# Conditional convolution and adapter layer: 14 filler products, copies of V ahead of turns, five turns of the third group and the whole first scan on VectorE

## The edit

The filler products go from 18 to 14. ScalarE copies V of group 1 ahead of the last three turns of group 0, and the turns of group 3 for heads 0 to 4 are made on VectorE by `some_turns`, while ScalarE makes heads 5 to 7. The kernel rows of groups 0 and 1 are made in the two halves of `psY` instead of `psV`, with a wait for them ahead of the direct products. `copy_u(1)` goes ahead of `copy_v(2)`, `sines(3)` ahead of the first two `k_rows`, and `sines(4)` ahead of `copy_u(3)`. In the first scan, VectorE does the exchange at all blocks: the three swaps of blocks 4 to 6 leave ScalarE. `powers(3)` goes ahead of the two lambda products, and the load of x of group 5 goes behind the windows 4 to 7.

```diff
@@ -40,7 +40,7 @@
 SLOTS = 32
 NT = B // 2
 
-WARM = 18
+WARM = 14
 WARM_GAP = 3
 WARM_TILE = 2
 PI = 3.141592653589793
@@ -261,7 +261,7 @@
         SLOT = (None, 0, 1, 2, 3, 0, 1, 2)
         UNIT_OF = (None, 0, 0, 1, 1, 2, 2, 3)
         PB = (4, 1, 0, 2, 3, 4, 1, 0)
-        SWAP_FROM = (4, 1, 1, ND)
+        SWAP_FROM = (ND, 1, 1, ND)
         SCAN = range(1, ND - 1)
 
         def step_ops(k, d):
@@ -303,7 +303,7 @@
         YQ = G // 2
 
         def k_bank(q):
-            return psV[:, k_at[q] % 2, 0:2 * Q]
+            return psY[:, 1 - q, 0:2 * Q] if q < 2 else psV[:, k_at[q] % 2, 0:2 * Q]
 
         def states(q):
             return st[:, SLOT[q] * G:SLOT[q] * G + G, :, :]
@@ -371,9 +371,9 @@
             store_row(2)
             load_toep(1)
             load_toep(2)
-            load_x(5)
             for i in range(4, HD):
                 load_window(i)
+            load_x(5)
             load_x(6)
             load_x(7)
             store_row(3)
@@ -479,7 +479,8 @@
 
                 pe.wait_ge(pows_ready, gen_at[q] + 1)
                 pe.wait_ge(coef_ready, 4)
-                pe.wait_ge(v_ready, (v - ND_DIR) * 2 + 2)
+                if q > 1:
+                    pe.wait_ge(v_ready, (v - ND_DIR) * 2 + 2)
                 if k_at[q] > 1:
                     pe.wait_ge(krow_ready, k_at[q] * 3 - 3)
                 for c in range(G):
@@ -489,11 +490,10 @@
                                    pows[PB[q]][:, c, 0:Q], start=True, stop=True)
                 mm.then_inc(k_made, 1)
 
-            def make_k_direct(q, v):
+            def make_k_direct(q):
 
                 pe.wait_ge(pows_ready, gen_at[q] + 1)
                 pe.wait_ge(lag_ready, 1)
-                pe.wait_ge(v_ready, (v - ND_DIR) * 2 + 2)
                 if k_at[q] > 1:
                     pe.wait_ge(krow_ready, k_at[q] * 3 - 3)
                 for c in range(G):
@@ -560,13 +560,14 @@
             make_v(1, 0)
             inject(1)
             make_v(2, 0)
-            make_k_direct(0, 2)
+            make_k_direct(0)
             make_k(1, 2)
             inject(2)
-            make_v(3, 2)
+            make_v(3, 0)
             inject(3)
             make_k(2, 3)
             make_k(3, 3)
+            pe.wait_ge(krow_ready, 6)
             direct(0, 0)
             direct(0, 1)
             make_v(4, 4)
@@ -769,34 +770,31 @@
             act.wait_ge(lag_args, 2)
             act.activation(lag_arg[:], lag_arg[:], ACT.Sin, scale=TWO_PI).then_inc(lag_act, 1)
             sines(2)
+            copy_v(1)
             turns(0, range(5, G))
-            copy_v(1)
-            turns(3, range(0, 2))
+            turns(3, range(5, 7))
             sines(0)
-            turns(3, range(2, G))
+            turns(3, range(7, G))
+            copy_u(1)
             copy_v(2)
-            copy_u(1)
+            sines(3)
             k_rows(0)
             k_rows(1)
-            sines(3)
             copy_u(2)
             copy_v(3)
             turns(4)
             k_rows(2)
+            sines(4)
             copy_u(3)
             k_rows(3)
-            sines(4)
             take_y(0, 0)
             turns(5, range(0, 4))
             act.activation(bias_in, bias_in, ACT.Identity,
                            scale=cst[ones_rows, C_SEL + 1:C_SEL + 2]).then_inc(bias_step, 1)
-            swap(0, 4)
             take_y(0, 1)
             turns(5, range(4, G))
-            swap(0, 5)
             turns(6, range(0, 2))
             copy_v(4)
-            swap(0, 6)
             sines(5)
             take_y(0, 2)
             turns(6, range(2, G))
@@ -953,6 +951,16 @@
             def col(k, n=1):
                 return tmp[:, k * H:(k + n) * H]
 
+            def some_turns(q, part):
+
+                if gen_at[q] > 2:
+                    dve.wait_ge(pows_ready, gen_at[q] - 2)
+                for c in part:
+                    some = mark(dve.tensor_scalar(turn[gen_at[q] % 3][:, c, :], cst[:, C_J + 1:C_J + NJ],
+                                                  rate[:, q * G + c:q * G + c + 1], cst[:, C_OFF:C_OFF + 1],
+                                                  ALU.mult, ALU.add))
+                dve.wait_ge(dve_step, some)
+
             def wrap(q):
 
                 dve.wait_ge(turn_ready, gen_at[q] + 1)
@@ -1160,13 +1168,14 @@
             powers(0)
             dve.wait_ge(dve_step, parts)
             dve.tensor_tensor(coef_lag[:, 0:HD, :], lag_whole[:, 0], lag_whole[:, 1], ALU.subtract).then_inc(lag_ready, 1)
+            some_turns(3, range(0, 5))
             wrap(3)
             magnitude(3)
             rotation(3)
+            powers(3)
             dve.wait_ge(act_param, 2)
             dve.tensor_tensor(lam_own[:], s_own, eq, ALU.mult).then_inc(lam_ready, 1)
             dve.tensor_tensor(lam_cross[:], s_cross, eq, ALU.mult).then_inc(lam_ready, 1)
-            powers(3)
             dve.wait_ge(lam_ready, 2)
             dve.wait_ge(zeros_stored, 32)
 
```

## What the kernel has to compute

```python
x = x + mask * (causal_conv(x, K) + D * x)        # along L = 1024, for 32 sequences and 64 heads
#   K[h, l] = 2 Re sum_n Ct[h, n] * exp(dt[h] * A[h, n] * l),   64 modes per head
x = x + x @ W.T + b + 2 * (x @ lora_A[slot]) @ lora_B[slot]   # a slot per sequence
```

## The kernel as it stood

| | before |
|---|---|
| median of 3 runs | 331.84 us |
| profiled execution: its own time, span of its profile | 331.9 us, 330.0 us |
| TensorE busy (matmul) | 312.8 us, 95% |
| VectorE busy | 231.4 us, 70% |
| ScalarE busy | 187.2 us, 57% |
| DMA | 42.10 MB, mean 128 GB/s |
| granted TensorE clock | 1.00 |
| chain that ended last | TensorE 72%, VectorE 13%, ScalarE 11% |

### Its profile

How to read it: one execution, slowest core, us unless ns; L and a number is a source line. 1 busy time by engine, 2 the same in 40 slices (tenths; PEclk the granted TensorE clock), 3 DMA queues, 4 the chain that set the end, 5 groups by cost and what they waited for, 6 DMA issues and landing times.

```text
span 330.0 us, 5322 instructions
## 1 busy us (share of the span) xinstructions
PE 312.8 (95%) x1800; PEld 262.6 (80%) x1800; DVE 231.4 (70%) x344; ACT 187.2 (57%) x321; POOL 4.5 (1%) x18
## 2 busy tenths in 40 slices
PE   0699999999999999999999999999999999999996
PEld 0588899998898898787788788788788788788784
DVE  6997898888999998999882582583573573573500
ACT  5999888889897986506607407307308308308202
POOL 0400000000000000000000000000000000000000
PEclk9999999999999999999999999999999999999999
DMA  7900789308902261213421422422422412413003
GB/s 250 425 17 4 224 272 389 140 0 286 351 6 64 64 218 39 99 38 119 174 80 73 173 73 82 165 71 92 163 63 101 165 52 111 157 50 120 7 0 127
DMA packets 23382, 42.10 MB, mean 128 GB/s; under 512 B 2616, under 2 KB 14280, under 8 KB 21962
## 3 DMA queue, kind: packets, MB, share of 16 engines
q1 hardware_dynamic: 23222, 41.69, 35.7%
q10 hardware_dynamic: 148, 0.26, 0.2%
HBM read 33.48 MB, written 8.46 MB: 127 GB/s over the span
## 4 chain that ended last, share of the span: by engine, by line
PE 72%; DVE 13%; ACT 11%; issue 3%; DMA 1%; DVEq 0%; ACTq 0%
PE psU L632 19%; PE psU L627 18%; PE psU L651 18%; PE psU L473 3%; PE psY L611 2%; PE psU L643 2%; ACT turn L673 2%; PE psY L546 2%; PE psY L551 2%; DVE sx L1027 2%; ACT sx L711 2%; ACT x L740 2%; DVE st L1029 2%; PE psY L516 1%; ACT sx L710 1%
## 5 line engine op out<-in xcount | busy, mean ns | idle before, releaser
L632 PE MATMUL psU<-w_hi,xs_lo 128*128 128x512 f32 x256 | 64.5, 398 | 0.0
L651 PE MATMUL psU<-w_lo,xs_hi 128*128 128x512 f32 x256 | 63.6, 395 | 0.0
L627 PE MATMUL psU<-w_hi,xs_hi 128*128 128x512 f32 x256 | 62.4, 395 | 0.1
L898 ACT ACTIVATE res<-psU 128x512 f32<-128x512 f32 x32 | 17.5, 595 | 77.4 <-PE psU L643 77.2
L627 PEld LDWEIGHTS psU<-w_hi,xs_hi 128*128 128x128 f32 x256 | 48.0, 188 | 12.1 <-issue 0.5
L651 PEld LDWEIGHTS psU<-w_lo,xs_hi 128*128 128x128 f32 x256 | 48.2, 188 | 11.5
L632 PEld LDWEIGHTS psU<-w_hi,xs_lo 128*128 128x128 f32 x256 | 47.4, 188 | 12.5 <-issue 1.6
L1263 DVE TENSOR_TENSOR xs_lo<-xt,xs_hi 128x1024 fp32r<-128x1024 f32 x16 | 19.6, 1225 | 34.2 <-ACT xs_hi L873 33.7
L1253 DVE TENSOR_TENSOR zt<-x,mask 128x1024 f32 (+1 forms) x15 | 30.0, 2002 | 1.4 <-DVE xt L1256 1.2
L546 PE MATMUL psY<-x,toep 128*128 128x256 f32 x96 | 29.1, 385 | 0.8 <-ACT x L740 0.8
L551 PE MATMUL psY<-st,pows 128*128 128x224 f32 x96 | 26.1, 354 | 0.1
(11 more groups left out here) (147 smaller groups left out, 400.5 us busy)
## 6 DMA issues: line engine op xcount, KB each, us to landing
x<-xT SPq DMA_DIRECT2D x8, 1024.0 KB, 8.7
xt<-xB SPq DMA_DIRECT2D x16, 512.0 KB, 3.9
out<-res SPq DMA_DIRECT2D x32, 256.0 KB, 2.1
window<-kdir SPq DMA_DIRECT2D x8, 512.0 KB, 6.3
toep<-kpad SPq DMA_DIRECT2D x7, 512.0 KB, 3.9
w_raw<-wT SPq DMA_DIRECT2D x1, 2048.0 KB, 8.4
w_raw<-wT SPq DMA_DIRECT2D x2, 1024.0 KB, 11.5
a_raw<-loraA SPq DMA_DIRECT2D x32, 64.0 KB, 2.1
```

The source lines that it names most:

```text
L627: pe.matmul(acc(u, cols), xs_hi[u][:, c, :], w_hi[:, c, cols], start=(c == 0), stop=False)
L632: pe.matmul(acc(u, cols), xs_lo[u][:, c, :], w_hi[:, c, cols], start=False, stop=False)
L651: pe.matmul(acc(u, cols), xs_hi[u][:, c, :], w_lo[:, c, cols], start=False, stop=False)
```

## Expected

Until 110 us a chain through VectorE and ScalarE bounds the kernel, then TensorE. Scan start 1.2 us earlier, scan perhaps 0.2 us longer, about 0.9 us carried: 331.84 - 0.9 = 330.9 us, range 330.2 to 331.7.

## On the chip

Change in run time: -0.52%.

| | before | after |
|---|---|---|
| median | 331.84 us (5 runs) | 330.21 us (5 runs, 330.13 to 330.43) |
| ratio to before, 95% interval | | 0.9948 [0.9937, 0.9959] |
| profiled execution: own time, span | 331.9 us, 330.0 us | 330.21 us, 328.4 us |
| busy TensorE / VectorE / ScalarE | 312.8 / 231.4 / 187.2 us | 310.4 / 234.4 / 181.5 us |
| first V starts | 21.53 | 20.34 (1.19 earlier) |

The kernel became 1.6 us faster, 0.5%. The whole gain is there when the first scan ends, and from there on every event of the table stands 1.58 us earlier: 1.08 us come from the opening, before the scan starts, and 0.50 us from the scan itself.

A forecast was written before the change was run, and what follows sets the result against it.

The forecast's parts named there:

- the filler hides 1.3 us of the start: At the start on TensorE: four fewer filler products are 1.8 us, of which 1.3 us can be had before the powers limit.
- the first scan starts 1.2 us earlier: At the opening's end: the first scan was expected to start near 33.9 instead of 35.13 us, 1.2 us earlier.
- the five turns on VectorE at 0.8 us: In the opening: five turns of group 3 made on VectorE cost it about 0.8 us, estimated from its other short operations.
- the scan itself is about even, perhaps 0.2 us longer on VectorE: In the first scan: VectorE gains 2.1 us of operations and loses a 2.43 us wait; about even, perhaps 0.2 us lost.
- the chain carries the rest to 110 us and TensorE doesn't hold it back: From the first scan's end to group 5's states' product at 109.86: about 0.9 us carried; TensorE, over 1 us earlier, doesn't limit.

## Review

### Why the forecast had the direction and the place right, and the size too small

**What made the kernel faster.** It ran 1.63 us faster (330.21 against 331.84, ratio 0.9948 [0.9937, 0.9959]). The first scan, which the later work stands behind, starts 1.08 us earlier (35.13 to 34.05), because the filler ends before the powers are ready, ScalarE copies V at once, and the second injection no longer waits for a copy behind six turns. It is 0.50 us shorter, because VectorE now makes the exchange of real and imaginary halves itself, and no longer waits 2.43 us for sines that stood behind the three swaps on ScalarE. These 1.58 us arrive unchanged at the states' product of group 5 (109.86 to 108.28) and at the end of the span (330.0 to 328.4). The opening's share is no sum of its parts: putting back either of the two that were put back takes about all of it. Up to that product, 18 filler products in the changed kernel cost 1.26 us (in its slowest execution, the one traced), and the five turns back on ScalarE 0.93 us. The three swaps back on ScalarE cost 0.47 us. With the load of x of group 5 alone put back ahead of the windows the median was 332.16 us, 1.0006 of the kernel before: the whole gain gone.

**That the filler hides 1.3 us of the start: right within 0.1 us.** The first V started 1.19 us earlier, at the powers' end, and the first injection 1.14 us.

**That the first scan starts 1.2 us earlier: nearly right, 1.08 us.** I had put the five turns on VectorE at 0.8 us; they took 1.36 us. They still pay: with them on ScalarE the second injection waited for ScalarE's copy until 30.67 instead of starting at 29.22, and the scan started at 35.02.

**That the scan itself is about even, perhaps 0.2 us longer on VectorE: this step failed.** It is the mis-sized term of the sum. From block 4 to its end it went from 14.79 to 14.29 us, 0.50 us shorter. The forecast's own two figures, 2.1 us of added operations and 2.43 us of wait, already give 0.3 us shorter. Counted with care they give 0.4 us: three more operations at 0.72 us from start to start are 2.16 us, while VectorE's idle time was 2.43 us for the sines of group 5 and 0.13 us for its turns, 2.56 us in all. (The last 0.1 us is in closer starts: where VectorE doesn't wait, the next independent operation starts 0.60 us after one of 0.69 us.) I called this even and took off 0.2 us for "the work shifting around them", which no row showed. With only the three swaps put back in the changed kernel, the wait was 2.43 us again, the stretch 14.77 us, and the time 330.89 us. Taken over to the kernel before alone, the scan on VectorE shortened the way to the product of group 5 by 0.49 us too, but the time by only 0.1 us, which can't be told from nothing.

**That the chain carries the rest to 110 us and TensorE doesn't hold it back: right.** The end of the first scan, the start of the second and that product all stand 1.58 us earlier. But the forecast carried 0.9 us where 1.58 us came: 0.7 us from the scan's term, less 0.1 us from its start, and 0.1 us lost in rounding. By the same sum with the right term, 331.84 - 1.2 - 0.5, it would have been 330.1 us.

**What the forecast left out: the place of the load.** It named no price for it. In the kernel before, TensorE waited only 0.16 us for a window in the old order, and I read that as a margin. It was a coincidence of two times. In the changed kernel with the old order of loads, counted from the first filler product, TensorE asked for the window 1.1 us earlier, and the load of x went out 1.6 us later and closer ahead of the windows. The window was late by 3.49 us in the profiled execution, one of the two slowest, and the times spread over 4 us even without the slowest (331.04 to 335.12 in eleven executions). This part of the change gives nothing by itself: in the kernel before, with the scan on VectorE, it left the distance to the product of group 5 where it was (98.38 against 98.39 us). It is what lets the other gains arrive.

**What ties the filler to the order on ScalarE.** In the old order half a microsecond off the filler brought nothing: in the kernel before with the scan alone moved, the full clock came early and the filler ended early (36 records in 10.22 us instead of 10.71). V started 0.5 us early, and the first injection still waited 0.93 us for ScalarE's copy and came no earlier. The old order with 14 products was not run. In the new order the copy stands ahead of the turns, and 18 products hold up ScalarE, the turns and VectorE behind them: the scan then started at 35.62 instead of 34.05, of which 0.3 us stand already at the first filler product.

**What stays open.** The smaller parts of the change, the kernel rows in `psY`, the sines of groups 3 and 4 ahead and the powers of group 3 ahead of the lambda products, were never put back alone, so their share of the 1.08 us is not shown. Device time and span differ by 1.8 to 1.9 us in five of the eight kernels and by 2.2 us in three, among them the two with the old opening and the new scan, whose gain of 0.5 us in the span showed as 0.1 to 0.25 us in the time. And the kernel with the five turns back on ScalarE spread over 2 us (331.54 to 333.62) for a reason that its one trace does not show. Neither of these two was tested.

### What to carry to other kernels

Where work moves off an engine that another one waits for, add up both sides from the rows, the operations added at their distance from start to start and the idle time that ends, and leave nothing to a round number: here 2.16 against 2.56 us, of a measured 0.50 us. A copy on a shared engine queue decides who gains from an earlier product, so look at what stands ahead of it before counting a gain, and at what stands behind it before letting it wait. When a kernel is made to start earlier, ask of each transfer with a small wait whether it was early or only just in time, and issue what is needed next ahead of the large load that is needed over 20 us later.

### What the runs showed of the hardware

The same filler took different times in different executions: 18 products 10.22, 10.63, 10.71 and 11.01 us, 14 products 8.09, 8.37, 8.49 and 8.98 us, and within one filler the pace doubles. These rows show it for the kernel before: stretch, TensorE's busy time and records, granted clock, DMA share and GB/s:

```profile
11.00:14.00 3.00, 3.00 (x7) 1.00 0.99 421
14.00:17.00 3.00, 3.00 (x10) 1.00 0.94 391
17.00:20.00 3.00, 3.00 (x15) 1.00 0.04 16
```

Seven records fall in the first 3 us and 15 in the last, though the clock column says 1.00 in all. That column is no reading before 16.46 us: there the trace's first record of the granted clock begins, at 1.00 (2.4 GHz), and ahead of it the trace holds none, which the column gives as 1.00. At this record the distance from one filler record to the next goes from 0.43 to 0.22 us, and so it does in all eight traces, where the first clock record begins between 14.85 and 17.39 us. The later it begins, the longer the filler: for 18 products 15.66, 16.46, 16.46 and 17.39 us go with 10.22, 10.63, 10.71 and 11.01 us, for 14 products 14.85, 15.22, 15.67 and 16.49 us with 8.09, 8.37, 8.49 and 8.98 us. Half the pace fits the lower level, 1.2 GHz, though no record states it. It isn't the loads of the start: in the kernel with the load of x put back the pace doubles at 15.0 us, with the DMA engines still at a share of 0.99 from 15 to 16 us.

The Trainium skill, in "TensorE: Matmul & The Clock Gate", section "What's actually happening", says that the count of products at the lower clock varies from run to run; the traces agree, with 9 to 14 filler records started ahead of the first clock record.

With 14 products even the longest filler ended before the powers, so that V started at 20.34 to 20.55 in four traces; with 18, the executions fell into two groups, 330.4 and 331.3 to 331.8 us.

After 3.49 us without work TensorE was granted 0.50 of its clock from 56 to 58 us, though it had worked again since 54.57, and the DMA wait of 3.49 us cost 1.7 us more in slower products (6.41 against 4.68 us for the same 32 records).

The turn of one head, 128 x 128 from float32 to int32, takes 336 ns as an operation of VectorE and 481 ns as one of ScalarE. Neighbours overlap: five in a row took 1.36 us on VectorE, and six took 2.40 us on ScalarE.
